# Two shared buffers at two places of a pass, and eleven more columns of rows fetched by ACT and SP

**Trace summary.** One profiled execution on the slowest core, in us unless ns is written; L12 is line 12 of the kernel. 1 busy time (PEld: TensorE's weight loads), 2 busy tenths in 40 slices (PEclk: granted clock), 3 DMA queues, 4 the chain that ended last, 5 costly groups with the idle time before them and its releaser, 6 DMA issues.

```text
span 4072.6 us, 60466 instructions
## 1 busy us (share of the span) xinstructions
PE 2162.3 (53%) x10076; PEld 1754.9 (43%) x10076; DVE 836.4 (21%) x1471; ACT 24.4 (1%) x57; POOL 3023.8 (74%) x3210
## 2 busy tenths in 40 slices
PE   0031297513966139651496415954169531697987
PEld 0020186402854128531385304843058421585954
DVE  0011121201212122120221212212122120222332
ACT  0000000000000000000000000000000000000001
POOL 7777777777777777777777777777777777777772
PEclk9965598756987569775698757977579775898988
DMA  2332153431534325343253422435224352446896
GB/s 66 69 70 45 29 146 96 128 80 29 154 92 125 79 45 146 88 138 61 53 146 87 140 53 65 139 89 144 43 78 131 93 147 30 120 134 188 305 361 251
DMA packets 281808, 456.23 MB, mean 112 GB/s; under 512 B 95574, under 2 KB 128998, under 8 KB 281382
## 3 DMA queue, kind: packets, MB, share of 16 engines
q1 hardware_dynamic: 162112, 344.52, 27.5%
q0 software_dynamic: 102528, 105.19, 11.7%
q10 hardware_dynamic: 16742, 2.26, 1.9%
HBM read 451.66 MB, written 0.01 MB: 111 GB/s over the span
## 4 chain that ended last, share of the span: by engine, by line
POOL 48%; issue 20%; SPq 18%; PE 11%; DMA 3%; DVE 1%; POOLq 0%; DVEq 0%; ACT 0%
POOL rows L302 46%; SPq L852 13%; PE sums L683 8%; SPq L279 3%; POOL shared L302 2%; DMA weights<-in_w 1%; SPq L811 1%; PE first_sum L525 1%; PE sums L540 1%; DVE pooled L365 1%; DMA shared<-in_emb_table,idx_b 0%; DMA rows<-in_emb_table,idx_a 0%; DMA rows<-in_emb_table,idx_b 0%; PE first_sum L540 0%; POOLq L325 0%
## 5 line engine op out<-in xcount | busy, mean ns | idle before, releaser
L302 POOL DMA_INDIRECT rows<-in_emb_table,idx_a x1792 | 1690.9, 944 | 553.1 <-issue 545.9
L302 POOL DMA_INDIRECT rows<-in_emb_table,idx_b x1280 | 1207.7, 943 | 390.6 <-issue 387.9
L683 PE MATMUL sums<-hidden,weights 128*128 128x256 f32 (+1 forms) x4160 | 908.6, 379 | 182.9 <-DMA weights<-in_w 181.6
L683 PEld LDWEIGHTS sums<-hidden,weights 128*128 128x128 f32 x4160 | 769.7, 197 | 322.9 <-issue 219.2
L508 PE MATMUL turned<-ident,pooled 128*128 128x128 f32 x195 | 52.7, 365 | 1251.3 <-DVE pooled L365 1224.4
L365 DVE TENSOR_REDUCE pooled<-rows 128x64 f32<-128x512 f32 x360 | 363.5, 1018 | 1417.3 <-DMA rows<-in_emb_table,idx_b 1152.7
L525 PE MATMUL first_sum<-feat,weights 128*128 128x256 f32 (+1 forms) x1664 | 469.0, 449 | 301.1 <-DVE feat L378 221.8
L683 PE MATMUL sums<-feat,weights 128*128 128x256 f32 (+1 forms) x2496 | 541.9, 382 | 127.7 <-DMA weights<-in_w 127.7
L508 PEld LDWEIGHTS turned<-ident,pooled 128*128 128x128 f32 x195 | 28.7, 176 | 1274.7 <-DVE pooled L365 1240.4
L683 PEld LDWEIGHTS sums<-feat,weights 128*128 128x128 f32 x2496 | 471.9, 200 | 196.2 <-issue 132.4
L525 PEld LDWEIGHTS first_sum<-feat,weights 128*128 128x128 f32 x1664 | 377.1, 243 | 374.1 <-issue 120.6
(11 more groups left out here) (49 smaller groups left out, 270.5 us busy)
## 6 DMA issues: line engine op xcount, KB each, us to landing
shared<-in_emb_table ACTq DMA_DIRECT2D x8192, 0.2 KB
shared<-in_emb_table SPq DMA_DIRECT2D x7680, 0.2 KB
weights<-in_w SPq DMA_DIRECT2D x140, 768.0 KB
weights<-in_w SPq DMA_DIRECT2D x70, 1024.0 KB
weights<-in_w SPq DMA_DIRECT2D x80, 896.0 KB
weights<-in_w SPq DMA_DIRECT2D x100, 384.0 KB
rows<-in_emb_table,idx_a POOLq DMA_INDIRECT x1792
weights<-in_w SPq DMA_DIRECT2D x50, 512.0 KB
```

What stands on the lines that cost most here:

```text
L302: return pool.indirect_dma_start(out=to[:, at * DIM:(at + 1) * DIM], out_offset=None, in_=table, in_offset=bass.IndirectOffsetOnAxis(ap=id ...
L683: last = nc.tensor.matmul(sums[:, bank, 0:N], block_of(j, k, m), inputs[:, k, 0:N], start=(k == 0), stop=(k == ROWS[i] - 1))
```

**Timings so far.**

- time, median of 3 runs: 4079.1 us (4079.05 to 4079.36)
- the profiled execution: 4074.39 us, span 4072.6 us
- busy POOL, PE, PEld, DVE, ACT: 3023.8, 2162.3, 1754.9, 836.4, 24.4 us
- POOL's indirect DMAs: 1792 + 1280 into `rows`, 132 into `shared`
- rows fetched by ACT and SP: 8192 and 7680, of 0.2 KB
- chain that ended last: POOL 48%, issue 20%, SPq 18%, PE 11%, DMA 3%, DVE 1%

**Reference program.**

```python
pooled = emb_table[x].sum(axis=2)              # x: 2048 x 26 x 8, rows of 64 f32
feat = pooled.reshape(x.shape[0], -1)          # 2048 x 1664
for w1, b1, w2, b2 in blocks:                  # hidden 1024, 1024, 512
    h = jax.nn.relu(feat @ w1 + b1)
    feat = jax.nn.relu(h @ w2 + b2 + feat)
return jax.nn.sigmoid(feat @ lin_w + lin_b)
```

**Patch.**

- `shared` is used as two homes. In a wide pass, home 0 takes chunk 7 of unit 0 and home 1 takes chunk 12 of unit 1; chunk 12 of unit 0 now goes to slots. The narrow pass uses home 0, the first 64-sample pass home 1, the second home 0, all for chunk 12.
- Each home is fetched into as soon as that home's last use has been summed, not the whole pass before.
- ACT takes 5 columns in place of 4 in unit 1 of each wide pass (7 more in all) and 3 in place of 2 in each 64-sample pass; SP takes 2 in place of none in the first of these. That is 11 columns fewer for POOL.
- The indices of both 64-sample passes have a tile of their own, loaded once near the start.
- SP begins the next pass's rows earlier, and its weights at other points between them. ACT does the last fetches before it finishes the passes ahead of them, and the first 64-sample pass's logits are kept behind the narrow pass's.

```diff
-Kind = namedtuple("Kind", "units members lent")
-WIDE = Kind(2, 8, (4, 4))
-NARROW = Kind(1, 8, (4, 4))
-HALF = Kind(1, 4, (0, 2))
+Kind = namedtuple("Kind", "units members homes lent")
+WIDE = Kind(2, 8, ((0, 7), (1, 12)), ((4, 4), (4, 5)))
+NARROW = Kind(1, 8, ((0, 12),), ((4, 4),))
+HALVES = [Kind(1, 4, ((1, 12),), ((2, 3),)), Kind(1, 4, ((0, 12),), ((0, 3),))]
+HOMES = 2
...
+    def home_freed(p, home, f):
+
+        def place(kind):
+            return max(n for n, (g, u, h) in enumerate(fills(kind))
+                       if home_of(kind, g, u) == home and (h == f or kind in HALVES))
+
+        if not isinstance(p, int):
+            return fills_before(p) + (BASE - len(fills(WIDE)) + place(WIDE) + 1)
+        for q in reversed(range(p)):
+            if any(home == used for used, _ in KINDS[q].homes):
+                return BASE + fills_before(q) + place(KINDS[q]) + 1
+        return BASE
+
+    def slot_freed(p, kind, m):
+
+        if m >= SLOTS:
+            return fills_before(p) + (BASE + in_slots(kind)[m - SLOTS] + 1)
+        kind_before = KINDS[p - 1] if isinstance(p, int) and p else WIDE
+        return fills_before(p) + (BASE - len(fills(kind_before)) + in_slots(kind_before)[m - SLOTS] + 1)
...
+            act.dma_start(half_at[:, :, :], half_idx.rearrange("h p c -> p h c")).then_inc(half_idx_loaded, 16)
...
             def fetch(p, kind):
-
-                act.wait_ge(fills_pooled, BASE + fills_before(p))
-                act.sem_inc(act_fetch_begun, 1)
                 for n, (u, b, j) in enumerate(loads_of(kind, 1)):
+                    home, _ = kind.homes[u]
+                    if (b, j) == (0, 0):
+                        act.wait_ge(fills_pooled, home_freed(p, home, 1))
+                        act.sem_inc(act_fetch_begun, 1)
                     at = rows_at(ACT_ENGINE, 1, p, n)
                     for s in range(LOADED):
-                        act.dma_start(lent_home(u, 1, b, j * LOADED + s), row_of(at[s])
-                                      ).then_inc(act_landed[u][j], 16)
+                        act.dma_start(lent_home(home, 1, b, j * LOADED + s), row_of(at[s])
+                                      ).then_inc(act_landed[home][j], 16)
...
-            for p in range(WIDE_PASSES, PASSES):
-                fetch(p, KINDS[p])
-                finish(p - 1, KINDS[p - 1])
+            assert PASSES == WIDE_PASSES + 3
+            fetch(PASSES - 3, NARROW)
+            fetch(PASSES - 2, KINDS[-2])
+            finish(PASSES - 4, WIDE)
+            fetch(PASSES - 1, KINDS[-1])
+            finish(PASSES - 3, NARROW)
+            finish(PASSES - 2, KINDS[-2])
             help_last(PASSES - 1)
...
-                for n, (u, b, j) in enumerate(loads):
-                    at = rows_at(SP_ENGINE, 0, p, n)
+                def load_second_half():
+
+                    sp.wait_ge(fills_pooled, fills_before(p) + BASE)
+                    load_idx(p, kind, 1)
+
+                for step, (q, of, n, (u, b, j)) in enumerate(loads):
+                    home, _ = of.homes[u]
+                    if (b, j) == (0, 0):
+                        if u == 1 and before_it is not None:
+                            load_second_half()
+                        sp.wait_ge(fills_pooled, home_freed(q, home, 0))
+                        sp.sem_inc(sp_fetch_begun, 1)
+                    at = rows_at(SP_ENGINE, 0, q, n)
...
-                            step = 2 * n + s // (LOADED // 2) + 1
-                            loaded = load_due(min(parts, int(parts * step / (over * steps))))
...
+                            share = (2 * step + s // (LOADED // 2) + 1) / steps
+                            loaded = load_due(max(loaded, min(parts, int((share - first) / (last - first) * parts))))
...
-            stage(0, WIDE, 1, None, 0.75)
+            stage(0, WIDE, [(0, WIDE)], None, 0, 0.75)
             sp.wait_ge(lent_at_ready, 2 * FPC)
-            with sp.Fori(1, WIDE_PASSES - 1) as p:
-                stage(p, WIDE, p + 1, p - 1, 0.75)
-            stage(WIDE_PASSES - 1, WIDE, WIDE_PASSES, WIDE_PASSES - 2, 0.75)
-            stage(WIDE_PASSES, NARROW, WIDE_PASSES + 1, WIDE_PASSES - 1, 1)
+            with sp.Fori(1, WIDE_PASSES) as p:
+                stage(p, WIDE, [(p, WIDE)], p - 1, 0.2, 0.75)
+            assert PASSES == WIDE_PASSES + 3
+            stage(PASSES - 3, NARROW, [(PASSES - 3, NARROW), (PASSES - 2, KINDS[-2])], PASSES - 4, 0.4, 0.95)
             for p in range(HALF0, PASSES):
-                stage(p, HALF, p + 1 if p + 1 < PASSES else None, p - 1, 1)
+                stage(p, KINDS[p], [], p - 1, 0, 1)
```

More of the change, by code:

```diff
@@ L25, in passes_of @@
 def passes_of(batch):
-    last = [NARROW, HALF, HALF]
+    last = [NARROW] + HALVES
     wide = batch - sum(samples_of(kind) for kind in last)
@@ L33, in loads_of @@
 def loads_of(kind, f):
-    return list(product(range(kind.units), range(kind.lent[f]), range(QUARTERS)))
+    return [(u, b, j) for u in range(kind.units) for b in range(kind.lent[u][f]) for j in range(QUARTERS)]
 def build_rec(nc, r_x, half_idx, lent_data, table, w1s, b1s, w2s, b2s, lin_w, lin_b, out):
@@ L59, in build_rec @@
     WIDE_PASSES = KINDS.count(WIDE)
-    HALF0 = KINDS.index(HALF)
-    assert KINDS[:WIDE_PASSES] == [WIDE] * WIDE_PASSES and KINDS[HALF0:] == [HALF] * 2
+    HALF0 = KINDS.index(HALVES[0])
+    assert KINDS[:WIDE_PASSES] == [WIDE] * WIDE_PASSES and KINDS[HALF0:] == HALVES
     WSLOTS = 4
@@ L64, in build_rec @@
     IDX_HALF = 7
-    LAST = CHUNKS - 1
     OWN = FIELDS - FPC
     SLOTS = 12
-    LOADS = max(len(loads_of(kind, f)) for kind in KINDS for f in range(FPC))
+    LOADS = [max(len(loads_of(kind, f)) for kind in KINDS) for f in range(FPC)]
     ROW_BYTES = DIM * 4
@@ L111, in fills, with home_of, in_slots @@
         return [(g, u, f) for g in range(CHUNKS) for u in range(kind.units)
-                for f in ((0,) if kind is HALF else range(FPC))]
-    def in_homes(kind):
-        return sum(g == LAST for g, _, _ in fills(kind))
+                for f in ((0,) if kind in HALVES else range(FPC))]
+    def home_of(kind, g, u):
+        home, chunk = kind.homes[u]
+        return home if g == chunk else None
+    def in_slots(kind):
+        return [n for n, (g, u, _) in enumerate(fills(kind)) if home_of(kind, g, u) is None]
     def fills_before(p):
@@ L120, in rows_before, with landed_by, kept, lent @@
     def rows_before(p):
[L121 to L136, removed]
+        return before(p, lambda kind: len(in_slots(kind)) // SLOTS * BAG * 16)
+    def landed_by(p, of, home, f):
+        return before(p + 1, lambda kind: sum(of(kind, u, f) for u in range(kind.units)
+                                              if kind.homes[u][0] == home))
+    def kept(kind, u, f):
+        return kind.members - kind.lent[u][f]
+    def lent(kind, u, f):
+        return kind.lent[u][f]
+    BASE = len(fills(WIDE))
+    def home_freed(p, home, f):
[13 more added lines that the diff above has]
+        return fills_before(p) + (BASE - len(fills(kind_before)) + in_slots(kind_before)[m - SLOTS] + 1)
+    HALF_N = samples_of(HALVES[0])
+    HALF_MEMBERS = HALVES[0].members
     GROUPS = P // HALF_N
@@ L197, in build_rec @@
         idx_b = sb("idx_b", [P, WIDE.units, (CHUNKS - IDX_HALF) * FPC * BAG], r_x.dtype)
-        lent_idx = [sb(f"lent_idx_{f}", [LOADS, PASSES * LOADED], r_x.dtype) for f in range(FPC)]
-        lent_at = [sb(f"lent_at_{f}", [LOADS, PASSES * LOADED], r_x.dtype) for f in range(FPC)]
+        half_at = sb("half_at", [P, PASSES - HALF0, FIELDS * HALF_MEMBERS], r_x.dtype)
+        lent_idx = [sb(f"lent_idx_{f}", [LOADS[f], PASSES * LOADED], r_x.dtype) for f in range(FPC)]
+        lent_at = [sb(f"lent_at_{f}", [LOADS[f], PASSES * LOADED], r_x.dtype) for f in range(FPC)]
         rows = sb("rows", [P, SLOTS, BAG * DIM])
-        shared = sb("shared", [P, WIDE.units, FPC, BAG * DIM])
+        shared = sb("shared", [P, HOMES, FPC, BAG * DIM])
         pooled = sb("pooled", [P, CHUNKS, WIDE.units, P])
@@ L240, in build_rec @@
         idx_b_loaded = sem("idx_b_loaded")
+        half_idx_loaded = sem("half_idx_loaded")
         first_lent_loaded = sem("first_lent_loaded")
@@ L244, in build_rec @@
         rows_landed = [sem(f"rows_landed_{s}") for s in range(SLOTS)]
-        pool_landed = [[sem(f"pool_landed_{u}_{f}") for f in range(FPC)] for u in range(WIDE.units)]
-        sp_landed = [[sem(f"sp_landed_{u}_{q}") for q in range(QUARTERS)] for u in range(WIDE.units)]
-        act_landed = [[sem(f"act_landed_{u}_{q}") for q in range(QUARTERS)] for u in range(WIDE.units)]
+        pool_landed = [[sem(f"pool_landed_{h}_{f}") for f in range(FPC)] for h in range(HOMES)]
+        sp_landed = [[sem(f"sp_landed_{h}_{q}") for q in range(QUARTERS)] for h in range(HOMES)]
+        act_landed = [[sem(f"act_landed_{h}_{q}") for q in range(QUARTERS)] for h in range(HOMES)]
         fills_begun = sem("fills_begun")
@@ L283, in rows_at, with lent_home, in_second, logits_at @@
```

(149 more changed lines are left out.)

2 lines of the change are left out of this document (1 added, 1 removed).

**After the run.** Change in run time: +1.1%.

The changed kernel took 4122.6 us (median of 4 runs, 4111.9 to 4133.4) against 4079.1 for the kernel before: slower by a ratio of 1.0107 (95% interval 1.0073 to 1.0141). In a second measurement it was 1.0125 (1.0107 to 1.0142), with the same spread. The kernel before stays within 4 us.

What follows compares the result with a forecast made beforehand. POOL was taken to bound the kernel until 65 us before the end. Eleven columns fewer (13.7 us) and the index wait removed (some 3.9) sum to -17.6 us, if ACT delivers: 4062 us, range 4057 to 4071.

Steps and rivals of the forecast that it cites:

- the tail: The 65 us after POOL's last column, products waiting for weights: forecast to move forward with it and stay as long.
- finishing a pass some 4.5 more: about 493 of 498: ACT in a wide pass: 1152 rows about 489 us plus some 4.5 for finishing, within the 498.2 a pass lasts after.
- The other term: ACT's row fetches in a wide pass: 431 us for 1024 rows, so 1152 rows cost about 489 us.
- crept ahead: ACT, no longer idle between passes, gains about 5 us a pass; its last row lands near 3965, 25 us to spare.
- POOL's own gain: On POOL: 11 columns fewer at 1.25 us, 13.7 us, plus some 3.9 from the index wait; 17.6 us in sum.
- the wait on the indices: POOL's single 4.2 us wait on a 64-sample pass's indices: its own index tile removes it, some 3.9 us gained.
- The rival that I gave 8 in 100: ACT's column costs 1 us more than 54; last rows about 50 us late, time near 4110 us; slower had chance 0.08.

**Why the prediction was wrong.**

The forecast was 4062 us (4057 to 4071), 17.6 us faster than before; measured were 4122.6, 43.5 slower.

**The main cause.** ACT's last row was issued 48 us after POOL's last column (4043.7 against 3995.3), VectorE waited 27 us for it, and the tail moved with it. ACT was that late because finishing a pass (writing out its result and coming round to the next row) costs it 26 to 30 us in six passes and 7 in the seventh, 171.4 in all. Most of that is a wait of 17 to 23 us for the store of the result, which stands behind 32 to 48 of ACT's own rows. With this wait alone moved a pass later, ACT's last row came at 3952, 40 us ahead of POOL, and the kernel took 4092 in place of 4122.6. The other 30 us then were SP's: its rows and weights came late to the short passes. With seven of SP's columns given to POOL as well, the time was 4068.1, set by POOL. The changed kernel's own trace has both: VectorE summed the last of the fills that POOL makes alone 20 us after POOL's last column, and only then waited the 27 us for ACT. Among the waits that came before were 10.5 us of TensorE's for weights and 9.9 us of VectorE's for ACT to be done with a result.

**The step that failed: "finishing a pass some 4.5 more: about 493 of 498".** The forecast let ACT keep up: 489 us for the 1152 rows of a wide pass and 4.5 for finishing it, within the 498 that POOL needs. The second term, for which the forecast names no row, was mis-sized by a factor of six. In the kernel before ACT's next fetch begins 63 us after the store, and I read all of that as waiting for the pass to end. The first 16 us were the store landing, hidden there; with the wait moved, the kernel before took the same time as ever (1.0002). Early fetching removed the idle time that hid it. The other term was too high: 431 us for 1024 rows make 485 for 1152, not 489, and 472 to 482 were measured. Together they make loop passes of 498 to 510 us, where I had 493, so ACT never crept ahead of POOL's 498.

**What was left out: SP.** The prediction asked only whether ACT keeps up. Before, SP rested 41 us or more at the end of each wide pass, with the same 8 columns in it. After the change no rest there was longer than 19 us, and in the kernel with ACT's wait moved SP's last rows came at 3793 in place of 3750. The two also press on each other. In six stretches of 300 us and more, one in each of six wide passes, SP issued 2.2 rows per us before and 2.1 after (1.9 in the first); rows of the two together began at 4.5 per us before and 4.3 to 4.5 after. If that is a limit which they share, which was not tested, the 2176 rows that they now fetch in a wide pass need 484 to 506 us, an estimate from these rates, and POOL gives them 498. With 7 columns taken from SP and nothing done for ACT, ACT's rows took 51 us less and its finishing 25 less, its last row came at 3968, and the kernel took 4068.9. With 7 columns taken from ACT instead it took 4068.8. So no one of the two is the sole cause: eleven more columns left them with no slack together, and seven columns from either bring POOL back as the bound.

**What was right.** POOL's own gain: its last column came 12.4 us earlier in one profiled run and 17.3 in another, for 17.6 forecast, with the wait on the indices gone. From the last fill's sum to the end it took 62 us before and 65 after, so the tail moved with that sum and grew a little. With seven of the eleven columns given back, the four that remain should be worth 4 x 1.25 + 3.9 = 8.9 us; the kernels that gave them back gained 5 to 7 (ratios 0.9987 and 0.9983). In the one with ACT's wait moved as well, POOL's last column came 8.3 us earlier and the time from it to the end was 1.7 us longer.

**The rival that I gave 8 in 100** had each of ACT's columns 1 us dearer than 54, its last rows 50 us late and the time near 4110. The lateness was the size that it named, but not for its reason: a column cost ACT 52.9 us, not 55, so the size that it had right was luck.

**Open.** That fewer rows of SP's make ACT's rows cheaper is shown; by what they hinder each other was not tried, and the limit of 4.3 to 4.5 rows per us is a guess from the rates. Nor was a way to keep all eleven columns and reach 4062. Single runs of the changed kernel lie anywhere from 4111 to 4133 us, and why it scatters more than the others is open too. Of ten runs with ACT's wait moved, one took 4072.1 us and the others 4087 to 4097; that is open as well.

**What to carry to other kernels.**

Idle time before an engine's next start can hide waits that are its own: before starting it earlier, list what it waits for inside the gap, the landing of its last DMA above all. A wait for a store that only protects its source belongs ahead of the next write of that source. And where two helpers take work from a bound engine, count the slack of both per pass, since relieving either one here (seven columns given back) was worth more than 50 us.

**What the runs showed of the hardware.**

- In two profiled runs of the changed kernel, a store of 1 KB landed 16 to 24 us after its issue when 32 to 49 rows of 256 bytes on the same engine's queue had not begun, and in 4.4 to 4.5 us behind 10. With none of them ahead, stores of 256 or 512 bytes landed in 1.0 to 1.1 or in 4.1 to 4.3 us, and one of 1 KB, in the kernel with seven columns taken from ACT, in 5.1.
- ACT's price for a column of 128 row fetches depends on what SP does beside it: 52.9 us on average with SP's 62 columns and 52.2 with 55, or 53.3 and 52.2 with the wait for the store moved. Its very last column, when SP fetches no rows, took 48 us.
